# Matmuls of constants ahead of three waits of TensorE, in an attention and mixture-of-experts kernel

## The chip, the cores and the metric

The kernel runs on one core of one Trainium2 chip. The metric is the device time of one execution in microseconds (us), and the number quoted for a kernel is the median of several runs. The engines are TensorE (PE: matmuls; PEld: its weight loads), VectorE (DVE), ScalarE (ACT), GpSimd (POOL) and SyncE (SP, which issues DMAs).

## The reference, cut to what matters

The input x is 4 sequences of 256 tokens by 256 features in 32-bit floats. The reference computes

```
x = x + xattn(layernorm(x), ctx)       # 16 heads, linear attention with relu features
x = x + ffn(layernorm(x))              # 8 experts, top 2, capacity 160, and a shared expert

q' = relu(q @ Wqf.T); k' = relu(k @ Wkf.T) * mask
kv = k'.T @ v;  out = (q' @ kv) / (q' @ sum(k') + 1e-8);  out @ Wo.T + bo
logits = x @ gate_w; the two best experts of each token, in order of arrival up to capacity
```

Everything is 32-bit. The kernel gets this accuracy out of the faster matmul format (fp32r) by splitting each operand into a high and a low half and adding three products (`split3`).

## The kernel before, in words

All engines run programs written out by hand, each in its own fixed order, and meet at semaphores. TensorE's program is what matters here. It begins with `spin(28)`: 28 matmuls of the constant tile `ones` by itself (64 by 64, plain 32-bit floats) into PSUM bank 7, whose result nobody reads, while the first inputs are on their way. Then come keys, values, turned inputs, key features and queries of sequence 0, and a loop over the sequences (`for b in range(B - 1)`, and the last one written out after it). In it each stage waits for the halves that ScalarE ("high", a copy or activation out of PSUM) and VectorE ("low", the difference) make of the stage before.

The 8 PSUM banks are dealt out in the order of the list `ORDER`. `bank_of(g)` waits until the group that last held the bank has been evacuated, and returns the bank. `done(stage, b, j)` waits until that group itself has been evacuated. `turn` transposes four 128x128 tiles by a matmul with the identity matrix. All of these are waits of TensorE's queue: what stands behind them in the program doesn't start.

Three places are touched:

- `query_features(b)` for b = 0: it follows `project_queries(0)` and begins with the wait for `q_lo` of sequence 0 (VectorE, L1390). On VectorE that stands behind the four `kf_lo` (L1400). The bank of group ("qf", 0, 0) is bank 0, last held by the keys of sequence 0, for which `key_features(0)` has waited already.
- `turn_back(b)` for b = B - 2 = 2, that is the call for sequence 2 in the part written out for the last sequence: it follows `turn_key_values(3)` (L1044) and waits for `o32`, the divided outputs (`divide`, L1478 to L1480 on VectorE), then transposes them (L929). Its bank is bank 1, last held by query features 2 of sequence 3 (`qf_lo`).
- `logits(n)` for n = 0: the router's logits of sequences 0 and 1. It follows `turn_normed(1)` (L929) and waits for `xt_lo` of sequence 1 (VectorE, L1364). Its bank is bank 3, last held by the first half of the key-values of sequence 3, which ScalarE copies to `kvm` (L708). Behind it come `attention_out(2)`, `turn_logits(0)` and `attend(3)`, and on the other engines the choice of experts of sequences 0 and 1, whose rows GpSimd sends out.

After the attention come the shared expert, the 8 experts (two of them, then a loop of three times two) and a tail of the shared expert. Their order and code are not touched.

Of the kernel before, what the change touches and what calls it, by code (L numbers as in the profile page):

```python
# [38 lines left out]
B, S, D = 4, 256, 256  # L39
# [4 lines left out]
NH, HD, FD = 16, 16, 64  # L44
# [68 lines left out]
def build_program(nc, x, ctx, attw, wch, adw, gw, bcol_d, bexp_d, brow_d, cst_d, dest_d, pre_d, xbuf, ybuf, out):  # L113
# [4 lines left out]
    with ExitStack() as stack:  # L118
        def sb(name, shape, dt, on=stack):
            return on.enter_context(nc.sbuf_tensor(name, shape, dt))  # L120
# [5 lines left out]
        ps = [stack.enter_context(nc.psum_tensor(f"bank{i}", [P, 512], F32)) for i in range(8)]  # L126
# [5 lines left out]
        ones = sb("ones", [P, FD], F32)  # L132
# [18 lines left out]
        lg = sb("lg", [P, NT, E], F32)  # L151
# [127 lines left out]
        def split3(w_h, w_l, m_h, m_l):  # L279

            return ((w_h, m_h), (w_h, m_l), (w_l, m_h))
# [58 lines left out]
        def wait_finished(eng, group):  # L340

            if group[0] == "kv":
                eng.wait_ge(kv_copied, 2 * group[1] + group[2] + 1)
            elif group[0] == "lg":
                eng.wait_ge(lg_copied, group[1] + 1)
            elif group[0] == "qkv":
                eng.wait_ge(qkv_copied, 2 * group[1] + group[2] + 1)
            else:
                eng.wait_ge(att_evac, EVAC[group])
# [550 lines left out]
        def _(eng):  # L900
            pe = nc.tensor

            def mm(dst, pairs, last_inc=None, start=True, stop=True):

                for n, (w, m) in enumerate(pairs):
                    ins = pe.matmul(dst, w, m, start=start and n == 0, stop=stop and n == len(pairs) - 1)  # L906
                return ins

            def bank_of(g):

                n = AT[g]
                before = [ORDER[i] for i in range(n) if BANK[i] == BANK[n]]
                if before:
                    wait_finished(eng, before[-1])
                return ps[BANK[n]]

            def done(stage, b, j=0):

                wait_finished(eng, (stage, b, j))

            def full(ins):
                ins.then_inc(att_full, 1)

            def turn(g, src):

                bank = bank_of(g)
                for k in range(KD):
                    for tt in range(TT):
                        ins = pe.transpose(bank[:, k * S + tt * P:k * S + tt * P + P],  # L929
                                           src(tt)[:, k * P:k * P + P], ident)  # L930
                full(ins)
# [4 lines left out]
            def project(stage, b, i, src_hi, src_lo):  # L936

                bank = bank_of((stage, b, 0))
                for m in range(KD):
                    pairs = []  # L940
                    for k in range(KD):
                        wh, wl = aw(i, k * D + m * P, P)
                        pairs += split3(wh, wl, src_hi[:, k, :], src_lo[:, k, :])
                    ins = mm(bank[:, m * S:m * S + S], pairs)
                full(ins)

            def project_rows(g, i, src_hi, src_lo):

                bank = bank_of(g)
                for tt in range(TT):  # L950
                    pairs = []
                    for k in range(KD):
                        mh, ml = aw(i, k * D, D)
                        pairs += split3(src_hi[:, k, tt * P:tt * P + P], src_lo[:, k, tt * P:tt * P + P], mh, ml)
                    ins = mm(bank[:, tt * D:tt * D + D], pairs)
                full(ins)
# [38 lines left out]
                                    full(ins)  # L995

            def query_features(b):
                done("q", b)
                banks = [bank_of(("qf", b, i)) for i in range(4)]
                for k in range(KD):  # L1000
                    for p in range(3):
                        for i in range(4):
                            rows_i, cols_i = slice(GP * i, GP * i + GP), slice(KFW, KFW + QFW)
                            w, m = split3(aw_hi[WF][rows_i, cols_i], aw_lo[WF][rows_i, cols_i],
                                          q_hi[rows_i, k, :], q_lo[rows_i, k, :])[p]
                            ins = pe.matmul(banks[i][:, S * k:S * k + S], w, m, start=p == 0, stop=p == 2)  # L1006
                            if p == 2 and k:
                                full(ins)
# [61 lines left out]
                    full(ins)  # L1070

            def turn_back(b):
                done("to", b, 1)
                turn(("tb", b, 0), lambda tt: o32[:, tt, :])

            def spin(n):


                for _ in range(n):
                    pe.matmul(ps[7][0:FD, 0:FD], ones[:, :], ones[:, :], start=True, stop=True)  # L1080

            eng.wait_ge(pool_const, 1)
            spin(28)
            project_keys(0)
            project_values(0)
# [5 lines left out]
            def logits(n):  # L1091

                lo, hi = ROUNDS[n]
                done("t2", TT * hi // 4 - 1)
                if n == 0:
                    eng.wait_ge(const_ready, 3)
                bank = bank_of(("lg", n, 0))
                pairs = []
                for k in range(KD):
                    pairs += split3(gate_hi[:, k, :], gate_lo[:, k, :], xt_hi[:, k, lo * P:hi * P], xt_lo[:, k, lo * P:hi * P])  # L1100
                full(mm(bank[0:GP, 0:(hi - lo) * P], pairs))
# [25 lines left out]
            for b in range(B - 1):  # L1127
                if b:
                    key_features(b)
                    attend(b - 1)  # L1130
                query_features(b)
                key_values(b)
                turn_queries(b + 1)
                if b:
                    turn_outputs(b - 1)
                project_values(b + 1)
                turn_key_values(b)
                if b:
                    turn_back(b - 1)
                project_keys(b + 1)  # L1140
                project_queries(b + 1)
                if b >= 2:
                    turn_normed(b - 2)
                if b:
                    attention_out(b - 1)

            b = B - 1
            key_features(b)
            attend(b - 1)
            query_features(b)  # L1150
            key_values(b)
            turn_outputs(b - 1)
            turn_key_values(b)
            turn_back(b - 1)
            turn_normed(b - 2)
            logits(0)
            attention_out(b - 1)
            turn_logits(0)
# [49 lines left out]
            turn_outputs(B - 1)  # L1208
            shared_hidden(0, 0, range(2, 4))
            turn_back(B - 1)  # L1210
            turn_normed(B - 2)
            eng.wait_ge(w_lo[1], 1)
            shared_hidden(0, 0, range(4, 6))
            attention_out(B - 1)
            logits(1)
            shared_hidden(0, 0, range(6, 7))
            turn_logits(1)
# [9 lines left out]
            turn_normed(B - 1)  # L1227
            shared_hidden(1, 1, range(1))
            logits(2)
            shared_hidden(1, 1, range(1, 2))  # L1230
            turn_logits(2)
# [545 lines left out]
```

## Time and profile before

| | us |
|---|---|
| median of 3 runs | 277.28 |
| the three runs | 278.45, 275.43, 277.28 |
| the profiled execution's own time | 275.59 |
| its span, first to last instruction | 273.6 |
| TensorE busy in the span | 261.3 (95%) |
| mean granted clock of TensorE | 1.000 |

The profiled execution is another run than the three. Its rows show the span; 2.0 us of its time lie outside. "Granted clock" is the share of full speed at which TensorE's clock ran, as the profile records it. A matmul of plain 32-bit floats appears as two rows of the profile, so 28 calls of `spin` are 56 rows.

### The profile page before, as it was taken

The numbers are of one execution on the slowest core, as the hardware profiler recorded it, in microseconds if no ns is written. First come the engines' busy times: TensorE is split into PE (matmuls) and PEld (weight loads), VectorE is DVE, ScalarE is ACT, GpSimd is POOL, SyncE is SP. The second block draws the span as 40 slices with busy tenths as digits, with TensorE's granted clock in tenths as the row PEclk, the third lists the DMA queues.
The fourth block names the chain that finished last, engine by engine and source line by source line (L and its number), as shares of the span: only waits on it lengthen the run. The fifth ranks groups of instructions, "written<-read, shape, count | busy, mean of one in ns | idle before, by whom it ended". The sixth has DMA issues, their size and how long they took to land.

```text
span 273.6 us, 6021 instructions
## 1 busy us (share of the span) xinstructions
PE 261.3 (95%) x2078; PEld 252.0 (92%) x2078; DVE 212.0 (77%) x510; ACT 170.0 (62%) x338; POOL 96.8 (35%) x126
## 2 busy tenths in 40 slices
PE   8869999999699999899999999999999999999996
PEld 8868999999499989899999999999999999998895
DVE  1796989887678879989696886949789596835875
ACT  4786778787575457285774849659386774806400
POOL 1484594493547658000032040411405023052100
PEclk9999999999999999999999999999999999999999
DMA  6990699020042221705629084490925714010464
GB/s 202 330 327 3 184 334 333 4 91 12 13 144 77 80 76 56 230 24 189 190 71 340 2 253 163 115 312 2 294 111 179 245 38 162 2 34 16 137 199 153
DMA packets 27094, 39.20 MB, mean 143 GB/s; under 512 B 6671, under 2 KB 20774, under 8 KB 27072
## 3 DMA queue, kind: packets, MB, share of 16 engines
q1 hardware_dynamic: 24592, 34.71, 39.4%
q0 software_dynamic: 1920, 3.86, 4.1%
q10 hardware_dynamic: 560, 0.34, 0.4%
q8 instruction: 13, 0.21, 0.3%
q14 instruction: 9, 0.07, 0.1%
HBM read 29.26 MB, written 10.52 MB: 145 GB/s over the span
## 4 chain that ended last, share of the span: by engine, by line
PE 84%; DVE 8%; ACT 3%; issue 2%; DMA 2%; POOL 1%; SPq 0%; DVEq 0%
PE bank L906 72%; DVE h_lo L1364 2%; PE bank L929 2%; PE bank L1262 2%; PE bank L993 2%; PE bank L1248 2%; DMA raw<-in_attw 2%; PE bank L1006 1%; POOL sw_lo L514 1%; PE bank L1301 1%; DVE h_hi L1568 1%; DVE o L1480 1%; DVE qf_lo L1400 1%; PE bank L1044 1%; DVE xt_lo L1364 1%
## 5 line engine op out<-in xcount | busy, mean ns | idle before, releaser
L598 POOL DMA_INDIRECT ybuf<-yw,to_row x24 | 27.1, 1130 | 71.9 <-ACT yw L849 67.0
L1364 DVE TENSOR_TENSOR ew_lo<-raw,ew_hi 128x1024 fp32r<-128x1024 f32 (+1 forms) x40 | 44.6, 1117 | 0.5
L1364 DVE TENSOR_TENSOR h_lo<-h_all,h_hi 128x320 fp32r<-128x320 f32 (+1 forms) x80 | 41.5, 518 | 2.7
L1568 DVE CAST h_hi<-h_all 128x320 fp32r<-128x320 f32 (+1 forms) x80 | 25.8, 322 | 22.4 <-ACT h_all L732 22.0
L906 PE MATMUL bank<-h_hi,ew_hi 128*128 128x320 f32 x128 | 40.7, 318 | 0.0
L906 PE MATMUL bank<-xe_hi,ew_hi 128*128 128x320 f32 x128 | 39.8, 311 | 0.0
L906 PE MATMUL bank<-xe_hi,ew_lo 128*128 128x320 f32 x128 | 39.6, 309 | 0.0
L906 PE MATMUL bank<-h_lo,ew_hi 128*128 128x320 f32 x128 | 39.6, 309 | 0.0
L906 PE MATMUL bank<-h_hi,ew_lo 128*128 128x320 f32 x128 | 39.6, 309 | 0.0
L906 PE MATMUL bank<-xe_lo,ew_hi 128*128 128x320 f32 x128 | 39.6, 309 | 0.0
L732 ACT ACTIVATE h_all<-bank,bexp 128x320 f32<-128x320 f32 x64 | 31.9, 530 | 9.1 <-PE bank L906 5.0
L807 ACT ACTIVATE ew_hi<-raw 128x1024 fp32r<-128x1024 f32 x32 | 32.9, 1054 | 0.0
L906 PEld LDWEIGHTS bank<-xe_hi,ew_hi 128*128 128x128 f32 x128 | 24.1, 188 | 0.1
L906 PEld LDWEIGHTS bank<-h_hi,ew_hi 128*128 128x128 f32 x128 | 24.1, 188 | 0.0
L906 PEld LDWEIGHTS bank<-h_lo,ew_hi 128*128 128x128 f32 x128 | 24.1, 188 | 0.0
L906 PEld LDWEIGHTS bank<-xe_lo,ew_hi 128*128 128x128 f32 x128 | 24.1, 188 | 0.0
L906 PEld LDWEIGHTS bank<-xe_hi,ew_lo 128*128 128x128 f32 x128 | 24.0, 188 | 0.0
L906 PEld LDWEIGHTS bank<-h_hi,ew_lo 128*128 128x128 f32 x128 | 24.0, 188 | 0.0
L870 ACT ACTIVATE ye<-bank,bexp 128x320 f32<-128x320 f32 x16 | 7.6, 525 | 22.8 <-PE bank L1301 22.8
L551 POOL DMA_INDIRECT xbuf<-rows,slot_i x16 | 16.7, 1045 | 9.5 <-DVE slot_i L1472 5.7
L589 POOL TENSOR_TENSOR to_row<-meta,dest 112x2 int32<-112x2 int32 x8 | 1.8, 225 | 42.5 <-DMA meta<-xbuf 42.5
L906 PE MATMUL bank<-xt_hi,sw_hi 128*128 128x256 f32 (+1 forms) x48 | 15.9, 332 | 0.0
(226 smaller groups left out, 741.8 us busy)
## 6 DMA issues: line engine op xcount, KB each, us to landing
raw<-in_wch SPq DMA_DIRECT2D x36, 512.0 KB, 5.6
xbuf<-pre SPq DMA_DIRECT2D x1, 2580.0 KB, 12.4
ybuf<-pre SPq DMA_DIRECT2D x1, 2048.0 KB, 17.6
yk<-ybuf SPq DMA_DIRECT2D x4, 512.0 KB, 5.9
xg<-xbuf SPq DMA_DIRECT2D x8, 224.0 KB, 4.1
raw_ad<-in_adw SPq DMA_DIRECT2D x9, 160.0 KB, 2.2
ctx_raw<-in_ctx SPq DMA_DIRECT2D x4, 256.0 KB, 6.7
raw<-in_attw SPq DMA_DIRECT2D x4, 256.0 KB, 5.3
```

The costliest lines, as they stand in the source:

```text
L551: g.indirect_dma_start(out=xbuf, out_offset=bass.IndirectOffsetOnAxis(ap=slot_i[:, t, k:k + 1], axis=0), in_=rows[:, t, :], in_offset=None ...
L598: g.indirect_dma_start(out=ybuf, out_offset=bass.IndirectOffsetOnAxis(ap=idx, axis=0), in_=yw[par][0:n, j, :], in_offset=None, bounds_chec ...
L732: a.activation(h32[m][:, 0:n], ps[m % 3][:, 0:n], ACT.Gelu, bias=bias[:, m:m + 1]).then_inc(gelu_done, 1)
L807: a.activation(ew_hi[q][:, :], raw[q][:, :], ACT.Copy).then_inc(w_hi[q], 1)
L870: a.activation(ye[:, d, :], ps[3 + d][:, 0:SLOTS], ACT.Identity, bias=bexp[par][:, MH + d:MH + d + 1]).then_inc(y_evac, 1)
L906: ins = pe.matmul(dst, w, m, start=start and n == 0, stop=stop and n == len(pairs) - 1)
L929: ins = pe.transpose(bank[:, k * S + tt * P:k * S + tt * P + P], src(tt)[:, k * P:k * P + P], ident)
L993: ins = pe.matmul(banks[2 * tt + i][:, S * k:S * k + S], w, m, start=p == 0, stop=p == 2)
L1248: ins = pe.transpose(ps[5 + k][:, j * SP:j * SP + n], xg[par][0:n, j, k * P:k * P + P], ident[0:n, 0:n])
L1262: ins = pe.transpose(bank[0:n, c:c + P], ye[:, d, j * SP:j * SP + n], ident)
L1364: return v.tensor_tensor(dst, src, hi, ALU.subtract)
L1568: v.tensor_copy(h_hi[:, m, 0:n], src[:, 0:n]).then_inc(h_hi_done, 1)
```

## The change

`spin` moves up, takes the bank as an argument (bank 7 if none is given), and is called in three more places: 16 calls ahead of the first query features, 7 ahead of the turning back of sequence 2's outputs, and 12 ahead of the first router. Each writes columns 0 to 63 of partitions 0 to 63 of the bank that the group behind it will fill from scratch. `bank_of` is called ahead of it, so the wait for that bank's earlier holder now stands ahead of the constants' matmuls.

```
+            def spin(n, bank=ps[7]):
+                for _ in range(n):
+                    pe.matmul(bank[0:FD, 0:FD], ones[:, :], ones[:, :], start=True, stop=True)
...
             def query_features(b):
+                if b == 0:
+                    spin(16, bank_of(("qf", 0, 0)))
                 done("q", b)
...
             def turn_back(b):
+                if b == B - 2:
+                    spin(7, bank_of(("tb", b, 0)))
                 done("to", b, 1)
                 turn(("tb", b, 0), lambda tt: o32[:, tt, :])
-            def spin(n):
-                for _ in range(n):
-                    pe.matmul(ps[7][0:FD, 0:FD], ones[:, :], ones[:, :], start=True, stop=True)
...
             def logits(n):
                 lo, hi = ROUNDS[n]
+                if n == 0:
+                    spin(12, bank_of(("lg", 0, 0)))
                 done("t2", TT * hi // 4 - 1)
```

## Rows read from the trace of the kernel before

**Rows 1.** The page, part 1: busy time, share of span, instructions.
```profile
PE 261.3 (95%) x2078; PEld 252.0 (92%) x2078; DVE 212.0 (77%) x510; ACT 170.0 (62%) x338; POOL 96.8 (35%) x126
```

**Rows 2.** The page, part 4: the chain that ended last, by engine.
```profile
PE 84%; DVE 8%; ACT 3%; issue 2%; DMA 2%; POOL 1%; SPq 0%; DVEq 0%
```

**Rows 3.** Waits of PE: line, releaser, us in total, times, longest us.
```profile
PE bank L906 <- DVE xt_lo L1364: 2.4, 2, 1.6
PE bank L1006 <- DVE q_lo L1390: 2.1, 1, 2.1
PE bank L929 <- DVE o L1480: 1.3, 2, 0.9
```

**Rows 4.** Windows: stretch, length, each engine's busy us (count), granted clock, DMA.
```profile
14.70:16.80 2.10, 0.01 (x1) 0.00 (x0) 2.10 (x6) 1.41 (x4) 1.93 (x4) 1.00 1.05 375
...
69.70:70.70 1.00, 0.06 (x2) 0.00 (x1) 0.89 (x5) 0.95 (x5) 0.40 (x1) 1.00 0.00 0
...
71.80:73.40 1.60, 0.00 (x0) 0.00 (x0) 1.29 (x2) 0.68 (x2) 1.60 (x1) 1.00 0.00 0
...
110.00:273.60 163.60, 160.51 (x1111) 157.36 (x1111) 125.18 (x254) 93.99 (x176) 30.11 (x41) 1.00 0.46 145
```

**Rows 5.** Timeline of PE, first 7 us: start, length, instructions merged (three windows).
```profile
1.06 5.75 PE L1080 MATMUL bank<-ones 128*64 128x64 f32 x56 [1.06 <-POOL minus_half L475]
...
5.28 0.63 PE L1080 MATMUL bank<-ones 128*64 128x64 f32 x4
...
6.30 0.51 PE L1080 MATMUL bank<-ones 128*64 128x64 f32 x6
```

**Rows 6.** Line L1080: ns min/median/max, first and last start, windows 5.5:5.7 and 6.5:6.6.
```profile
L1080 PE MATMUL bank<-ones x4: 314/314/314, 5.3 to 5.6; 128*64 128x64 f32 x4
...
L1080 PE MATMUL bank<-ones x6: 222/222/222, 6.3 to 6.6; 128*64 128x64 f32 x6
```

**Rows 7.** Timeline around the wait ahead of the first query features.
```profile
14.32 0.28 PE L906 MATMUL bank<-nt_lo,aw_hi 128*128 128x256 f32 x1
...
14.43 0.28 PE L906 MATMUL bank<-nt_hi,aw_lo 128*128 128x256 f32 x1
...
15.90 0.87 DVE L1390 SCALAR_TENSOR_TENSOR q_lo<-bank,bcol,q_hi 128x256 fp32r<-128x256 f32 x2
...
16.82 0.40 PE L1006 MATMUL bank<-q_hi,aw_hi 32*128 32x256 f32 x4 [2.11 <-DVE q_lo L1390]
...
17.05 0.29 PE L1006 MATMUL bank<-q_lo,aw_hi 32*128 32x256 f32 x4
...
17.16 0.29 PE L1006 MATMUL bank<-q_hi,aw_lo 32*128 32x256 f32 x4
```

**Rows 8.** Timeline around the waits ahead of turning back and router.
```profile
66.48 2.48 DVE L1400 SCALAR_TENSOR_TENSOR qf_lo<-bank,qf_hi 128x512 fp32r<-128x512 f32 x4 [1.45 <-ACT qf_hi L667]
...
67.70 0.61 ACT L708 ACTIVATE kvm<-bank 68x512 f32<-68x512 f32 x1
...
69.53 0.23 PE L1044 MATMUL bank<-cst,kvm 68*128 68x68 f32 x1
...
70.70 0.66 PE L929 MATMUL bank<-cst,o 128*128 128x128 f32 x4 [0.94 <-DVE o L1480]
...
71.52 0.27 PE L929 MATMUL bank<-cst,rows 128*128 128x128 f32 x1
...
73.44 0.42 PE L906 MATMUL bank<-xt_hi,gate_hi 128*32 128x512 f32 x1 [1.64 <-DVE xt_lo L1364]
...
73.69 0.39 PE L906 MATMUL bank<-xt_lo,gate_hi 128*32 128x512 f32 x1
```

**Rows 9.** Chain that ended last, in order of time: start, us, what.
```profile
15.90 0.88 DVE q_lo L1390 x2
...
16.82 0.99 PE bank L1006 x24
...
73.44 1.59 PE bank L906 x6
```

## The prediction

> **What bounds the kernel now.** Read the page's busy shares first [rows 1]: TensorE is busy 95% of the span, and the chain that ended last is TensorE's for 84% and VectorE's for 8% [rows 2]. So time is made of TensorE's work, and of the few moments in which it waits. The list of TensorE's waits [rows 3] gives them by releaser: the three places that the change touches are its longest, 2.1 us for `q_lo`, 0.9 us (the longer of two) for the divided outputs, 1.6 us (the longer of two) for `xt_lo`. The chain [rows 9] runs from VectorE's `q_lo` into the first query features, and through the router's matmuls at 73.44. The waits are therefore real: whoever delays the matmuls behind them delays the end. But what ends them is VectorE, and the change gives VectorE nothing. From 110 us to the end TensorE is busy for 160.5 of 163.6 us [rows 4], and the change doesn't touch that part.
>
> What then can matmuls without a purpose bring? Only a faster clock behind them. So the next view is the granted clock in these stretches. It is 1.00 in all three [rows 4], that is the higher of the two levels (2.4 GHz). Since that column misses the start (below), I check it by durations: behind the first wait matmuls of 256 columns follow each other at 0.11 us, from 17.05 to 17.16, as they did ahead of it, 14.32 to 14.43 [rows 7]. In this execution the waits cost no clock.
>
> **The price of one call.** No row shows a constant's matmul in the middle of the kernel, but the 28 calls at the start do: 56 rows in 5.75 us [rows 5]. They come at two paces. Around 5.3 us four take 0.63 us with 0.314 us for each [rows 5, 6], so starts are (0.63 - 0.314)/3 = 0.105 us apart. Around 6.3 us six take 0.51 us with 0.222 us each, so (0.51 - 0.222)/5 = 0.058 us apart. The clock column calls all of this 1.00, but the same work at about half the pace is the lower level (1.2 GHz), and the level rose in between, near 6.0 us. A call is two rows: 0.116 us at the higher level, 0.21 us at the lower. I take 0.116, since the matmuls ahead of each wait run at the higher level, and keep 0.21 for the range.
>
> **The first place, 16 calls.** They may start 0.12 us behind the last start of `project_queries`, at 14.55, or at the latest when that matmul ends, 14.71 [rows 7]. Their bank is free: `key_features(0)` has waited for the same evacuation. 32 x 0.058 = 1.86 us, so they end issuing between 16.41 and 16.57. The features started at 16.82. The calls fit, with 0.25 to 0.41 us to spare: cost 0.
>
> **The second, 7 calls.** 14 x 0.058 = 0.81 us. The last transpose of the key-values starts at 69.53 and ends at 69.76 [rows 8]; I let the calls start 0.06 us behind its start at the earliest, so they end at 70.40 to 70.57. The outputs' transposes started at 70.70: 0.13 to 0.30 us to spare, cost 0. Bank 1 was freed by the third of the four `qf_lo`, all over at 68.96 [rows 8].
>
> **The third, 12 calls.** 24 x 0.058 = 1.39 us from 71.59 to 71.79 on (the last transpose starts at 71.52 and ends at 71.79 [rows 8]), so to 72.98 to 73.18, ahead of 73.44: 0.26 to 0.46 us to spare, cost 0. Bank 3 was freed by the copy to `kvm`, over at 68.31 [rows 8], so the moved bank wait costs nothing. Were this cover gone, every 0.1 us would be paid in full, since each of the three stands in front of work on the chain.
>
> **Small things.** The first matmuls behind a wait are followed after 0.23 us instead of 0.11 (16.82 to 17.05 to 17.16 [rows 7]). If TensorE being active took that away, it would be a gain of 3 x 0.12 = 0.36 us; I take 0, because operands still arrive late and the weight load behind the wait still waits too, and keep the 0.36. VectorE and ScalarE meanwhile read other banks than the ones written, so I charge them nothing; the limit for this is the 0.13 us of the tightest spare.
>
> **The sum.** Against the profiled execution's own 275.59 us: 0 + 0 + 0 = 275.6, between 275.2 (the 0.36) and 278.3 (all calls at the lower level, below). That execution is 1.7 us under the median of 277.28, and inside the runs shown, 275.43 to 278.45. If the change does nothing, a new median falls where these four times lie; their mean is 276.7. **Forecast: 276.7, no change, its own range 275.3 to 278.3.**
>
> **Rival 1: the clock falls in these waits in other executions, and the change stops it.** The three runs differ by 3.0 us, in a kernel with a fixed order on one core. A fall of the clock would be worth that much: at the start TensorE needed from 1.06 to about 6.0 us [rows 5, 6] of back to back calls until the level rose. 4.9 us at the lower pace lose 4.9 x (1 - 0.058/0.105) = 2.2 us. The lowest run and the profiled one would be those without a fall, the others 1.7 to 2.9 us above them those with one. For it: sizes fit, and from 69.8 to 73.4 TensorE does eight transposes and nothing else. Against it: the only execution that can be looked into shows no fall in any wait. Result: 275.4 to 275.9, say 275.5, which is 0.6% below the median and so still within 1%.
>
> **Rival 2, the slower side: the calls outlast the waits.** Its place is the three waits, its price the pace of a constant's matmul, and the point of decision is the pace at which the calls fill the wait: 0.94/14 = 0.067 us for the second, 1.65/24 = 0.069 for the third, 2.11/32 = 0.066 for the first [rows 7, 8], counted from the last end. At 0.058 all fit; at 0.105 none does. Then the first runs 32 x 0.105 = 3.36 us from 14.55 to 14.71, to 17.91 to 18.07, 1.1 to 1.25 us late; the second is 0.4 to 0.5 us late, the third 0.7 to 0.9 us. In sum 2.2 to 2.7 us: 278.3 on the profiled execution, 278.9 to 279.4 on the forecast. It happens if the clock is low there, for which no row speaks; a part of it, some tenths, happens if VectorE is earlier in other executions.
>
> **Rival 3: the spread comes from the start.** The lower pace there lasted to about 6.0 us, while the first real matmul came at 7.00; if the rise comes at another time in each run, the median stays near 277.3 whatever is done in the waits. Rows give it little: a rise 1 us too late for the real work would cost it 1 x (1 - 0.058/0.105) = 0.45 us, not 1.7.
> The Trainium skill, page "TensorE: Matmul & The Clock Gate", section on what is actually happening, speaks against the change in this sense: it says that the number of slow matmuls at the start differs from run to run of one kernel, and that the ramp is worth less than 1% of a typical span. By it the time would stay at 277.3; the trace agrees in so far as the slow pace is seen at the start and nowhere else.
>
> **Rival 4: more than the median shows.** If every run but the luckiest has a fall, and the restart's 0.36 us is won too, the time is 275.4 - 0.4 = 275.0, or a little under if the profiled execution itself had a short fall that its records miss.
>
> **Chances.** Forecast 0.46, rival 1 0.28, rival 2 0.10, rival 3 0.08, rival 4 0.08. 1% is 2.8 us here, about what a measurement of this kernel can tell from no change: faster means under 274.5, slower over 280.05. Faster gets most of rival 4 and the end of rival 1, 0.09. Slower gets the upper end of rival 2 and of the runs' own spread, 0.05. The rest, 0.86, is within 1%. The range of 8 in 10 goes from 274.9, which takes in rival 1 and half of rival 4, to 278.6, which takes in the runs' own spread and the small end of rival 2.
>
> **What the changed kernel's profile would show.** Right: `spin` has 126 rows instead of 56; those of the three places are 0.058 us apart; the first query features start at 16.8, the outputs' transposes at 70.7, the router at 73.4; TensorE's busy time grows by about 1.86 + 0.81 + 1.39 = 4.1 us while the span stays at 273.6; the waits named `q_lo`, `o` and `xt_lo` shrink to their remainders of 0.1 to 0.5 us. Rival 1: the same profile, but runs that all lie near 275.5. Rival 2: calls 0.105 us apart and no wait left behind them, with the next group late by the same time. What would make me wrong: a clock that falls in the changed kernel or rises in a stretch where I read it as high, or calls that are spaced otherwise in the middle of the kernel than at the start.

## The result

The changed kernel takes 275.77 us (median of 22 runs, 275.32 to 276.90), the kernel before 277.25 us (22 runs, 275.43 to 278.51). The ratio is 0.9945, with a 95% interval of 0.9933 to 0.9958: 1.5 us, or 0.55%, less. That lies inside my range and within the 1% that I called no change, but it is not my forecast of 276.7. It is rival 1: in other executions than the profiled one the clock falls at the waits, and the change stops it. I had given it 0.28.

The profiled execution of the changed kernel took 275.72 us, with a span of 273.8 us, against 275.59 and 273.6 before. If only the two profiles are compared, the change does nothing. The first line of the page's part 1 shows the added work (compare [rows 1]):

```profile
PE 265.9 (97%) x2148; PEld 256.3 (94%) x2148; DVE 212.2 (77%) x510; ACT 169.9 (62%) x338; POOL 96.3 (35%) x126
```

TensorE has 70 rows and 4.6 us more, and the span grows by 0.2 us, which arises elsewhere (below). The waits of TensorE (line, releaser, us in total, times, longest us) answer to [rows 3]:

```profile
PE bank L906 <- DVE xt_lo L1370: 0.8, 1, 0.8
...
PE bank L935 <- DVE o L1486: 0.4, 1, 0.4
PE bank L935 <- POOL xn L493: 0.2, 1, 0.2
```

`q_lo` has left the list, and of the two waits for `xt_lo` and for `o` one each is left, elsewhere in the program. The wait for `xn` (GpSimd, the normed input of sequence 1) is new. (The lines of the changed file lie 6 or 8 further down: L1006 is L1014 here, L929 is L935, L1364 is L1370.) The timeline of the changed kernel, TensorE and VectorE, around the three places (start, length, instruction) answers to [rows 7, 8]:

```profile
14.21 0.28 PE L906 MATMUL bank<-nt_hi,aw_lo 128*128 128x256 f32 x1
14.42 2.08 PE L913 MATMUL bank<-ones 128*64 128x64 f32 x32
16.58 0.39 PE L1014 MATMUL bank<-q_hi,aw_hi 32*128 32x256 f32 x4
16.80 0.28 PE L1014 MATMUL bank<-q_lo,aw_hi 32*128 32x256 f32 x4
...
20.75 0.66 PE L935 MATMUL bank<-cst,xn 128*128 128x128 f32 x4 [0.22 <-POOL xn L493]
...
69.86 1.03 PE L913 MATMUL bank<-ones 128*64 128x64 f32 x14
70.87 0.66 PE L935 MATMUL bank<-cst,o 128*128 128x128 f32 x4
...
71.89 1.61 PE L913 MATMUL bank<-ones 128*64 128x64 f32 x24
73.61 0.42 PE L906 MATMUL bank<-xt_hi,gate_hi 128*32 128x512 f32 x1
```
```profile
15.66 0.86 DVE L1396 SCALAR_TENSOR_TENSOR q_lo<-bank,bcol,q_hi 128x256 fp32r<-128x256 f32 x2
...
70.39 0.42 DVE L1486 TENSOR_TENSOR o<-bank,rden 128x256 f32<-128x256 f32 x1
...
72.87 0.68 DVE L1370 TENSOR_TENSOR xt_lo<-bank,xt_hi 128x512 fp32r<-128x512 f32 x1
```

The calls fit. `q_lo` is over at 16.52 and the first query features start at 16.58; `o` ends at 70.81 and its transposes start at 70.87; `xt_lo` ends at 73.55 and the router starts at 73.61. That is 0.06 us behind the releaser each time, about as in [rows 7, 8]. The 32 rows of the first place are (2.08 - 0.22)/31 = 0.060 us apart. From the start of the last matmul ahead of the first calls to the first query features it is 2.37 us (14.21 to 16.58), and was 2.39 us (14.43 to 16.82 [rows 7]); from the outputs' transposes to the router it is 2.74 us in both. The 0.2 us by which the span is longer come at 20.75, where TensorE waits for `xn`; in the kernel before this transpose started at 20.61 without a wait. The kernel without the 12 calls (below), the same program up to there, had no such wait, so the calls by themselves don't account for it. So this execution shows the added work hidden, and no gain. The gain has to be looked for in executions in which the kernel before is slower.

### The profile page after: what moved, and what is told of

It is laid out like the page before. It is cut to its first block, busy times and chain, and to the rows that moved or that the text cites. A ratio compares the mean times of both kernels' runs of the same rounds, so it can differ in the third digit from the quotient of the medians.

```text
span 273.8 us, 6161 instructions
## 1 busy us (share of the span) xinstructions
PE 265.9 (97%) x2148; PEld 256.3 (94%) x2148; DVE 212.2 (77%) x510; ACT 169.9 (62%) x338; POOL 96.3 (35%) x126
## 4 chain that ended last, share of the span: by engine, by line
PE 83%; DVE 6%; SPq 3%; DMA 2%; ACT 2%; POOL 2%; issue 1%; DVEq 0%; POOLq 0%
PE bank L906 71%; DMA gate_raw<-in_gate 2%; DVE h_lo L1370 2%; PE bank L935 2%; PE bank L1268 2%; PE bank L999 2%; PE bank L1254 2%; PE bank L1014 1%; SPq L384 1%; SPq L380 1%; POOL sw_lo L514 1%; PE bank L1307 1%; PE bank L1052 1%; DVE h_hi L1574 1%; SPq L397 1%
## 5 line engine op out<-in xcount | busy, mean ns | idle before, releaser
L1370 DVE TENSOR_TENSOR ew_lo<-raw,ew_hi 128x1024 fp32r<-128x1024 f32 (+1 forms) x40 | 44.6, 1117 | 0.5
L1370 DVE TENSOR_TENSOR h_lo<-h_all,h_hi 128x320 fp32r<-128x320 f32 (+1 forms) x80 | 41.5, 519 | 2.7
```

Of the source, the lines that this page charges most:

```text
L1370: return v.tensor_tensor(dst, src, hi, ALU.subtract)
```

## The experiments

Every timed run comes with its mean granted clock. That turned out to be the instrument: in the comparisons that follow the runs of the kernel before stand in three groups. There are four comparisons (108 runs of it; variants compared together share theirs):

```
mean granted clock   runs   median us by comparison
0.998 to 1.000       15     276.00  276.21  275.68  275.75
0.992 to 0.994       60     277.46  277.46  277.32  277.12
0.987 to 0.988       33     278.88  279.04  278.77  278.73
```

In the changed kernel all 22 runs of the first comparison are at 0.999 or 1.000.

**None of the calls.** The changed file without the three calls.

```
-                if b == 0:
-                    spin(16, bank_of(("qf", 0, 0)))
-                if b == B - 2:
-                    spin(7, bank_of(("tb", b, 0)))
-                if n == 0:
-                    spin(12, bank_of(("lg", 0, 0)))
```

> The changed code with none of its three calls, so the instructions of the kernel before. Both theories: the times of the kernel before, ratio 1.000 within 0.002. Theory A (TensorE's clock falls in one of the waits in most runs): the runs stand in groups near 275.5, 277.2 and 278.5 us, and the mean granted clock of a run is lower the longer it took: a fall that costs 1.7 us is at least 3.4 us at the lower level, so about 1 - 3.4 x 0.5/273.6 = 0.994. Theory B (the spread is not the clock: DMA or the start): the same groups with a granted clock that is alike in all of them.

Measured: 277.83 us, ratio 1.0005 (0.9974 to 1.0036). By granted clock 1 run of 12 is at 1.000 (275.98 us), 6 at 0.993 to 0.994 (median 277.51), 5 at 0.987 to 0.988 (median 279.00). Theory B, the same clock in all groups, is out. This kernel's profiled execution took 278.74 us and is one of the third group, so it can be looked into. Its stretches of time (stretch, length, busy us and count of PE, PEld, DVE, ACT, POOL, granted clock, DMA share, GB/s):

```profile
15.00:17.10 2.10, 0.11 (x4) 0.11 (x4) 2.10 (x5) 1.95 (x6) 1.94 (x3) 1.00 1.05 392
17.10:17.60 0.50, 0.50 (x16) 0.50 (x20) 0.50 (x2) 0.00 (x0) 0.50 (x4) 0.70 1.04 405
17.60:18.00 0.40, 0.40 (x13) 0.40 (x12) 0.25 (x2) 0.09 (x1) 0.40 (x2) 0.50 1.00 395
18.00:20.60 2.60, 2.60 (x19) 2.38 (x16) 2.03 (x5) 2.17 (x5) 2.39 (x4) 0.50 0.53 210
20.60:21.00 0.40, 0.40 (x5) 0.40 (x4) 0.40 (x1) 0.02 (x1) 0.40 (x1) 0.86 0.00 0
73.40:75.10 1.70, 0.06 (x2) 0.01 (x1) 1.29 (x2) 0.73 (x2) 1.70 (x1) 1.00 0.00 0
75.10:75.50 0.40, 0.40 (x2) 0.26 (x3) 0.00 (x0) 0.00 (x0) 0.40 (x1) 0.78 0.00 0
75.50:78.70 3.20, 3.20 (x12) 2.07 (x11) 0.00 (x0) 0.96 (x2) 0.04 (x1) 0.50 0.55 165
78.70:79.00 0.30, 0.30 (x4) 0.30 (x3) 0.00 (x0) 0.30 (x1) 0.00 (x0) 0.94 0.07 27
```

There are two falls to half. In both of this execution TensorE had just come out of a wait: the clock is still at 1.00 through the 2.1 and the 1.7 us in which TensorE does nothing, and is low over the 3.4 us of matmuls behind them. In the first of the two the price can be read from the timeline of TensorE:

```profile
16.99 0.39 PE L1012 MATMUL bank<-q_hi,aw_hi 32*128 32x256 f32 x4 [2.10 <-DVE q_lo L1390]
17.22 0.35 PE L1012 MATMUL bank<-q_lo,aw_hi 32*128 32x256 f32 x4
17.35 0.43 PE L1012 MATMUL bank<-q_hi,aw_lo 32*128 32x256 f32 x4
17.56 0.43 PE L1012 MATMUL bank<-q_hi,aw_hi 32*128 32x256 f32 x4
...
20.13 0.41 PE L906 MATMUL bank<-kf_hi,v_lo 128*68 128x256 f32 x1
20.34 0.41 PE L906 MATMUL bank<-kf_hi,v_hi 128*68 128x256 f32 x1
20.55 0.36 PE L906 MATMUL bank<-kf_lo,v_hi 128*68 128x256 f32 x1
20.75 0.28 PE L906 MATMUL bank<-kf_hi,v_lo 128*68 128x256 f32 x1
20.87 0.28 PE L906 MATMUL bank<-kf_hi,v_hi 128*68 128x256 f32 x1
```

Matmuls of 256 columns start 0.21 us apart in the low stretch and 0.12 us apart behind it (and 0.11 us apart in [rows 7]). 3.4 us at the low level lose 3.4 x (1 - 0.12/0.21) = 1.5 us. The groups lie 1.3 to 1.6 us apart.

The Trainium skill, page "TensorE: Matmul & The Clock Gate", section "What's actually happening", says that the window in which the chip watches TensorE for its clock is free-running and does not start anew with a kernel. The runs fit that: one and the same program has none, one or two falls, and the rise at the start comes at another time in each execution. The constants of this one are still at the slow pace around 6.0 to 6.7 us (10 rows in 1.27 us), those of the kernel with only 7 and 12 calls already at the quick one around 4.3 to 5.0 us (16 rows in 1.12 us). The window itself no run shows.

**Only the first place** (16 calls; the other two left out).

```
-                if b == B - 2:
-                    spin(7, bank_of(("tb", b, 0)))
-                if n == 0:
-                    spin(12, bank_of(("lg", 0, 0)))
```

> Only the 16 calls ahead of the first query features. Theory A1 (the fall is in the 2.1 us wait at 14.7): the whole gain, median near 275.8, ratio 0.9945. Theory A2 (the fall is behind 69.8 us): ratio 1.000, runs near 277.2. Theory B: ratio 1.000, or anything that doesn't go with the place.

Measured: 277.33 us, ratio 0.9978 (0.9948 to 1.0009): 4 runs at 0.999 to 1.000, 6 at 0.993 to 0.994, 2 at 0.988. Neither A1 nor A2 alone. Its profiled execution has one fall, and it is the second of the two above; the windows:

```profile
72.00:73.50 1.50, 0.00 (x0) 0.00 (x0) 1.26 (x2) 0.62 (x2) 1.50 (x1) 1.00 0.00 0
73.50:74.00 0.50, 0.42 (x2) 0.25 (x3) 0.03 (x1) 0.00 (x0) 0.50 (x1) 1.00 0.00 0
74.00:77.00 3.00, 3.00 (x12) 2.03 (x10) 0.00 (x0) 0.95 (x2) 0.04 (x1) 0.50 0.56 175
```

**Only the second and third place** (7 and 12 calls).

```
-                if b == 0:
-                    spin(16, bank_of(("qf", 0, 0)))
```

> Only the 7 and 12 calls, nothing at 14.7 us. Theory A1: ratio 1.000, runs near 277.2. Theory A2 (the fall comes between 69.8 and 73.4 us, where TensorE does eight transposes in 3.7 us): the whole gain, median near 275.8, ratio 0.9945. Theory B: ratio 1.000.

Measured: 276.70 us, ratio 0.9959 (0.9932 to 0.9987): 6 runs at 1.000, 6 at 0.992 to 0.994, none lower. The profiled execution has one fall, the first of the two:

```profile
15.20:17.20 2.00, 0.01 (x1) 0.00 (x0) 2.00 (x6) 2.00 (x6) 1.83 (x4) 1.00 1.02 384
17.20:17.90 0.70, 0.60 (x16) 0.60 (x20) 0.70 (x3) 0.07 (x1) 0.70 (x4) 0.92 1.06 415
17.90:21.30 3.40, 3.40 (x30) 3.18 (x22) 2.82 (x9) 2.27 (x5) 3.19 (x5) 0.51 0.45 180
21.30:22.00 0.70, 0.70 (x9) 0.70 (x8) 0.60 (x2) 0.59 (x1) 0.42 (x1) 1.00 0.00 0
```

**Only the third place** (12 calls).

```
-                if b == 0:
-                    spin(16, bank_of(("qf", 0, 0)))
-                if b == B - 2:
-                    spin(7, bank_of(("tb", b, 0)))
```

> Only the 12 calls ahead of the router. Theory A2 with the fall in the last wait alone: ratio 0.9945. If the first of the two waits is needed as well: between 0.9945 and 1.000, with runs in both groups. Theory A1 and B: 1.000.

Measured: 277.21 us, ratio 0.9961 (0.9933 to 0.9988): 5 runs at 1.000, 7 at 0.994, none lower. From these three kernels: there are two places at which the clock falls, and at each it falls in a part of the runs. At the first it falls in 13 of the 24 runs that leave it empty, at the second in 8 of the 12 that leave it empty. That is 0.54 + 0.67 = 1.2 falls a run; the kernel before, counted by its groups, has (60 + 2 x 33)/108 = 1.17. One thing doesn't fit a single fall at each place: 2 of those 8 runs are at 0.988, which is twice the low time, with the first place filled. Their traces weren't kept; the control below has a trace in which the low stretch at the second place lasts twice as long. So a run at 0.988 can have two falls or one long one.

**Without the 7 calls, and without the 12.** Two kernels:

```
-                if b == B - 2:
-                    spin(7, bank_of(("tb", b, 0)))
```

> The change without its 7 calls. Theory A (each wait that ends in the clock's fall has to be filled, and the fall near 75 us is that of the 1.6 us wait): the 12 calls are enough, as they were alone (no run with two falls in 12), so no falls, all runs at a mean granted clock of 0.999 to 1.000, median near 275.9, ratio 0.9945 as for the whole change. Theory C (the two waits count as one, with eight transposes between them, so both have to be filled): some runs at 0.994, median between 275.9 and 277.4.

```
-                if n == 0:
-                    spin(12, bank_of(("lg", 0, 0)))
```

> The change without its 12 calls. Theory A: the fall near 75 us stays in about the share of runs it had with the 16 calls alone (8 of 12 had a fall), median near 277.3, ratio about 0.998. Theory C: breaking up the stretch from 69.8 to 73.4 us at its beginning is as good as at its end, so few falls, ratio near 0.995.

Measured: without the 7 calls 275.91 us, ratio 0.9923 (0.9895 to 0.9951), 8 runs, all at 0.999 or 1.000; without the 12 calls 275.98 us, ratio 0.9940 (0.9912 to 0.9968), 12 runs, all at 0.999 or 1.000. So theory A as I had put it for the second kernel is wrong: the wait for `xt_lo`, behind which the clock fell, may stay as empty as it was. This is the kernel without the 12 calls:

```profile
69.78 1.03 PE L913 MATMUL bank<-ones 128*64 128x64 f32 x14
70.79 0.65 PE L935 MATMUL bank<-cst,o 128*128 128x128 f32 x4
71.28 0.60 PE L935 MATMUL bank<-cst,rows 128*128 128x128 f32 x4
73.53 0.42 PE L906 MATMUL bank<-xt_hi,gate_hi 128*32 128x512 f32 x1 [1.64 <-DVE xt_lo L1368]
```

The wait of 1.64 us is there, and none of 12 runs has a fall, where 8 of 12 had one with the 16 calls alone. As far as these runs show, the second and the third place are one, the stretch from 69.8 to 73.4 us, and it is enough to fill either end of it.

**Half of the calls.**

```
-                    spin(16, bank_of(("qf", 0, 0)))
+                    spin(8, bank_of(("qf", 0, 0)))
-                    spin(7, bank_of(("tb", b, 0)))
+                    spin(3, bank_of(("tb", b, 0)))
-                    spin(12, bank_of(("lg", 0, 0)))
+                    spin(6, bank_of(("lg", 0, 0)))
```

> The change with 8, 3 and 6 calls in place of 16, 7 and 12: each wait is filled to half. If half is enough: no falls, median near 275.9. If the calls must reach to the end of the wait: falls in most runs, median near 277.4, two groups or three by granted clock (1.000, 0.994, 0.988). I expect something between, with falls in a third of the runs.

Measured: 275.91 us, ratio 0.9932 (0.9905 to 0.9960), 8 runs, all at 0.999 or 1.000. I had expected falls in a third of them.

**A quarter, and a single call** (4, 2 and 3 calls; 1, 1 and 1; edited in the same three lines).

```
-                    spin(16, bank_of(("qf", 0, 0)))
+                    spin(4, bank_of(("qf", 0, 0)))
...
-                    spin(16, bank_of(("qf", 0, 0)))
+                    spin(1, bank_of(("qf", 0, 0)))
```

> The change with 4, 2 and 3 calls in place of 16, 7 and 12. Half was enough (no run of 8 with a fall). If the calls work by filling the wait, a quarter leaves 1.6, 0.7 and 1.3 us of the waits empty and falls come back in a good part of the runs: median 276 to 277.4. If a small amount of work inside the wait is enough: no falls, 275.9.

> The change with one call in each of the three places: 0.12 us of work in waits of 2.1, 0.9 and 1.6 us. Theory A: as the kernel before, falls in about 85% of the runs, median 277.4. Theory D (any added matmul or the code's layout is enough): no falls, 275.9.

Measured: a quarter gives 276.25 us, ratio 0.9956 (0.9933 to 0.9979), with 12 of 13 runs at 0.998 to 1.000 and one at 0.994, which is the profiled one. The single calls give 277.36 us, ratio 0.9999 (0.9968 to 1.0029), with 2 runs at 1.000, 7 at 0.992 to 0.994, 3 at 0.987 to 0.988, the kernel before again. The quarter's first place, timeline and windows:

```profile
15.03 0.68 PE L913 MATMUL bank<-ones 128*64 128x64 f32 x8
17.19 0.39 PE L1014 MATMUL bank<-q_hi,aw_hi 32*128 32x256 f32 x4 [1.48 <-DVE q_lo L1396]
```
```profile
18.00:18.20 0.20, 0.20 (x9) 0.09 (x2) 0.08 (x2) 0.09 (x1) 0.20 (x1) 1.00 1.01 396
18.20:18.40 0.20, 0.20 (x2) 0.20 (x3) 0.06 (x1) 0.20 (x2) 0.20 (x1) 0.70 1.07 430
18.40:18.60 0.20, 0.20 (x3) 0.20 (x2) 0.17 (x2) 0.20 (x1) 0.20 (x1) 0.50 1.08 430
```

With 8 rows of constants and 1.48 us left empty the clock can still fall, but rarely: here at about 18.3, 1.1 us after TensorE's work came back. Falls are in 10 of 12 runs with single calls, in 1 of 13 with a quarter and in 0 of 8 with half. Whether half is safer than a quarter, so few runs can't tell.

**The control: the calls behind the wait.** The 16 calls of the first place, moved behind the wait that they were to fill; the other two left out.

```
             def query_features(b):
-                if b == 0:
-                    spin(16, bank_of(("qf", 0, 0)))
                 done("q", b)
                 banks = [bank_of(("qf", b, i)) for i in range(4)]
+                if b == 0:
+                    spin(16, banks[0])
```

> A control: the same 16 calls and none of the others, but behind the wait for the queries' low half, so they can't fill it. Theory A: the wait stays empty, the clock falls as often as in the kernel before, and the calls are paid for: 32 rows of 0.060 us = 1.9 us at the higher level, so 277.5 + 1.9 = 279.4 us, ratio 1.007. Theory D (what helps is not the filled wait but that there are more matmuls, or the code's new layout): fewer falls than in the kernel before, ratio under 1.003.

Measured: 280.41 us, ratio 1.0065 (1.0031 to 1.0099). Of 10 runs 2 are at 0.999 to 1.000, 2 at 0.994, 4 at 0.987 to 0.988 and 2 at 0.982. The falls are not fewer than before, and the calls are paid for: the two runs without a fall took 277.69 and 278.12, 1.5 and 1.9 us above the median of the three such runs of the kernel before beside them (276.21). Theory D is out: it is the place that helps, not more matmuls or other code. The median is 1.0 us above what I expected, since falls are more, and longer. In the profiled execution the second low stretch lasts twice as long, and it begins inside the wait: the clock falls at about 76.3, in the 1.64 us in which TensorE does nothing, almost 1 us ahead of the router's first matmul at 77.25.

```profile
76.20:76.40 0.20, 0.00 (x0) 0.00 (x0) 0.20 (x1) 0.09 (x1) 0.20 (x1) 0.72 0.00 0
76.40:77.20 0.80, 0.00 (x0) 0.00 (x0) 0.80 (x2) 0.00 (x0) 0.80 (x1) 0.50 0.00 0
76.50:83.40 6.90, 6.15 (x25) 4.52 (x26) 1.45 (x4) 3.02 (x4) 2.93 (x2) 0.52 0.26 78
```

**Twice the calls in the first place.**

```
-                    spin(16, bank_of(("qf", 0, 0)))
+                    spin(32, bank_of(("qf", 0, 0)))
```

> The change with 32 calls in place of 16 ahead of the first query features: they outlast the wait. The profile of the changed kernel has 32 rows in 2.08 us, starts 0.060 us apart, from 14.42, and the features at 16.58. 64 rows end issuing at 14.42 + 3.84 = 18.26. If a matmul that stands in front of the chain delays the end in full (as my prediction has it for this rival): 275.9 + 1.7 = 277.6 us, no falls, mean granted clock 1.000. If later waits swallow the delay: under 276.5.

Measured: 277.87 us, ratio 1.0031 (1.0006 to 1.0057), all 10 runs at 1.000. Timeline of TensorE, and the `q_lo` that it waited for:

```profile
14.72 0.28 PE L906 MATMUL bank<-nt_hi,aw_lo 128*128 128x256 f32 x1
14.93 3.95 PE L913 MATMUL bank<-ones 128*64 128x64 f32 x64
18.81 0.39 PE L1014 MATMUL bank<-q_hi,aw_hi 32*128 32x256 f32 x4
```
```profile
16.18 0.87 DVE L1396 SCALAR_TENSOR_TENSOR q_lo<-bank,bcol,q_hi 128x256 fp32r<-128x256 f32 x2
```

`q_lo` is over at 17.05 and the features start at 18.81: 1.7 us too late. The runs are 277.87 - 275.68 = 2.2 us above those of the kernel before, on the same chip at the same time, without a fall. The profiles place it. This execution's span is 2.3 us longer than that of the kernel before. Of these, 0.3 us are there ahead of the calls (the last matmul before them starts at 14.72, against 14.43). 1.7 us come at the calls: 4.09 us from there to the features, against 2.39. About 0.3 us come later, most of it among the experts, with a cause that I haven't traced. So the delay of this matmul on the chain is paid in full, and what is above it doesn't come at the calls. (In the same comparison the 12 runs of the quarter without a fall have a median of 276.18, also 0.5 us above.) The doubled calls cost more than the falls they save.

**The change once more.**

> The change itself once more, to compare it with those runs of the kernel before, on the same chip, in which the clock didn't fall. Theory A (the calls cost nothing by themselves; the whole gain is falls avoided): no falls, median within 0.1 us of the median of the kernel before's runs at a mean granted clock of 1.000. If the calls cost something: 0.2 to 0.3 us more than those, as the first comparison hints (median 275.77 against three lowest runs of 275.43 to 275.49).

Measured: 276.00 us (12 runs, 275.62 to 276.22, all at 1.000), ratio 0.9941 (0.9915 to 0.9966). The kernel before without a fall took 275.71 and 275.78 beside it (2 of 17 runs); in the four comparisons its 15 runs without a fall have a median of 275.77. If the calls cost anything, it is some 0.2 us; with so few such runs it can't be told from nothing. The profile shows no cost at the first place: here too the first query features start 2.39 us behind the last matmul ahead of the calls, and TensorE waits for `xn` at 21.25, this time for 0.35 us.

No variant beats the change by more than this noise. Half of the calls in each place does the same with more room ahead of the end of the wait.

## Why the prediction was right or wrong

- **What bounds the kernel** was right: the three waits end with VectorE, and what stands behind them is on the chain. The doubled calls show it for the first place, where 1.7 us of delay stay to the end. One reading was wrong: the three are not TensorE's longest waits. The list of the kernel before has a fourth, longer than the 0.9 us:

```profile
PE bank L906 <- DVE h_lo L1364: 1.2, 1, 1.2
```

It ends at 110.44, the change leaves it empty, and none of the 14 kept traces has a fall there. So a wait's place in that list doesn't say whether the clock falls.
- **The price of a call** was right: 0.058 us a row from the start of the kernel, 0.060 in the middle. All three fits are as worked out. Counted as there, the calls end issuing 0.2, 0.2 and 0.3 us ahead of the next group, each at or near the lower end of its range; the last row of the third place is over at 73.50, with the releaser at 73.55. TensorE's busy time grew by 4.6 us instead of 4.1.
- **The moved bank waits, and VectorE's banks**, cost nothing, as said.
- **"In this execution the waits cost no clock"** was true, and was the step that failed, because I let it stand for the kernel. The profiled execution was one of a kind that makes up 15 of 108 runs. The forecast (a new median falls where the four times lie, 276.7) rested on it, and what the runs showed is that 93 of 108 have one or two falls, which the change takes away. That 275.77 lies in the forecast's own range is luck as far as its mechanism goes: the range reached down to 275.3 because the runs before reached down to 275.43, and the whole gain, 1.5 us, is smaller than their spread. The wider range, from 274.9, took it in on account of rival 1.
- **Rival 1** had mechanism, place and result (275.5; measured 275.77 and 276.00). Its size was right in part by luck: I took one fall at 2.2 us, from the 4.9 us until the clock rose at the start, and let a run have one fall or none; the low stretch lasts 3.4 us, costs 1.5, and there can be two. What would have weighed for it: the three times shown were 275.43, 277.28 and 278.45, which are the three groups.
- **Rival 3**, the spread comes from the start, is refuted by the clocks of the runs, and by where the low stretches lie. In the profile of the kernel with none of the calls the constants are still slow at 6.7 us, and its first real matmuls, from 7.18 on, already have the quick pace. What is left of the spread without a fall, 275.3 to 276.9 in the changed kernel, has at least one source at the start: the first real matmul starts between 6.76 and 7.53 in the kept traces.
- **Rival 2**, calls that outlast the wait, didn't happen, and is real: see the doubled calls. The lower pace, on which its price was worked out, was not in force at the calls in either profile of the changed kernel, and all its 34 runs are at 0.999 or 1.000.
- **Rival 4** was right in that all but few runs have a fall (93 of 108), and wrong in its time: no run was at 275.0, the lowest of 34 is 275.32.
- **The small gain at the restart** (0.36 us) isn't there: in the changed kernel the second group of query features starts 0.22 us behind the first (16.58, 16.80), against 0.23 us (16.82, 17.05) in [rows 7].

## What to carry to other kernels

When runs of one program stand in groups, look at the granted clock of each run before explaining anything by the one profiled; that execution may be of the rare kind. A wait of TensorE may cost more than its own length, namely the clock of the matmuls behind it: here 1.5 us per fall, in over half of the runs, at a wait of 2.1 us and at a stretch of 3.7 us with eight transposes in it, and at one of 1.2 us in none of the kept traces. Matmuls of constants in the wait take that away and showed no cost as long as they ended before the releaser. Use fewer than fit: in front of the chain, what goes beyond the releaser is paid in full (1.7 us at the first place).

## What the runs showed of the hardware that I had not expected

- The clock may fall inside a wait, as the work comes back, or well after. At the first place it fell 0.3 to 1.1 us after the wait had ended (four traces). At the second it fell 0.2 us after the end of the wait (75.3 after 75.09), about 0.4 us after it with the 16 calls alone (74.0 after 73.58), just ahead of it with single calls (the trace below, where the router starts at 73.68), and almost 1 us ahead of it in the control.

```profile
73.40:73.60 0.20, 0.00 (x0) 0.00 (x0) 0.20 (x1) 0.00 (x0) 0.20 (x1) 0.88 0.00 0
```

- A low stretch lasted 3.4 us, also where TensorE was busy all through it; in the control one lasted 6.8 us.
- Calls that fill half of each wait kept the clock up in all 8 runs, calls at only one end of the stretch with two waits in all 20 (8 and 12); with single calls it fell in 10 of 12.
- The records of granted clock say 1.00 for the first 6 us, where the matmuls' pace shows the lower level [rows 5, 6]. A profile's clock column should be checked by durations there.
